# Attention tail: the last two units' value products with the exponentials as weights, two copies moved to ScalarE

## The chip, the cores and the metric

The kernel runs on the 8 cores of one Trainium2 chip, one program on every core, with no traffic between cores. Core b works on batch element b. The metric is the device time of the slowest core, in microseconds (us). The kernel before has a median of 49.96 us over 3 runs (49.93 to 50.12).

## The reference, cut to what matters

```python
x = x + xattn(layernorm(x), ctx, ctx, Wq, Wk, Wv, Wo)
x = x + moe_ffn(layernorm(x), Wg, ln_scale, ln_bias, W1, b1, W2, b2)

# xattn: 16 heads of 8 channels, 256 queries, 512 keys
attn = einsum('bhnc,bhlc->bhnl', qh * scale, kh)
attn = softmax(attn, axis=2)                 # over the queries n
attn = attn / sum(attn, axis=-1)             # then over the keys l
out = einsum('bhnl,bhlc->bhnc', attn, vh) @ Wo.T

# moe_ffn: 8 experts of 32 hidden channels; xhat is the normalised input
top1 = argmax(xt @ Wg.T)                     # one expert for each token
h = gelu((xhat * s_e + b_e) @ w1 + bb1); y += (top1 == e) * (h @ w2 + bb2)
```

The softmax runs over the queries. With the scores laid out as 128 keys by 256 queries, its sum is along a row, so ScalarE gives it with the exponential. The second normalisation, over the keys, is a division by a column of ones that is carried with the values.

## The kernel before, in words

A unit is one head and one block of 128 keys: 16 heads x 4 blocks = 64 units. For each, TensorE (PE) makes 128x256 scores, VectorE (DVE) their maximum over the row, ScalarE (ACT) the exponential `expd` and its row sum (L624). Two units share a PSUM bank, and four banks `scores0` to `scores3` (S[0] to S[3] in the code) go round. The values are weighed by the reciprocals of the sums (`v_hat`), and PE adds `v_hat`ᵀ·`expd` over the key blocks (L740). `v_hat` is the stationary operand there, 32 columns wide, and the 256 columns of `expd` stream past. The four heads of a group fall on four strips of 32 rows of the bank `o_acc`, so four units run side by side. Row 8 of a strip's slot holds the sum of the weights, by which the output is divided.

The 64 units are four groups of 16. Groups 0 to 2 are packed into one accumulation, copied (L461), transposed (L777) and normalised (L468, L470). The last group has an accumulation of its own. Its last eight units, 56 to 63, are weighed in pieces of 4, 2, 1 and 1 (`PIECES`, L480 to L484), each as soon as its exponentials are done.

The tail after the last exponential is a chain across engines. t is one of two blocks of 128 queries:

- DVE: reciprocal of unit 63's sum (L480), `v_hat` (L484). PE: its value product (L740).
- DVE copies `o_acc` to `o_sb` in two halves (L528), PE transposes them into `scores2` and `scores3` (L829), DVE makes reciprocals (L532) and products `o_n` (L536).
- PE transposes `o_n` (L836), ACT copies to `o_t` (L630), PE adds Wo·`o_t` to the residual x in `x2_bank(t)` (L841; the residual was put there by `start_x2`, L806). The same matmul gives the router's logits in 8 more columns.
- PE adds the hidden layer's product with `o_t` (L844) to one with x (`start_hidden`, L811).
- DVE: variance (L542 to L548); GpSimd (POOL): its power of -1/2 (L396); PE spreads it over partitions (L850). Meanwhile DVE finds the one-hot of the expert (L552 to L560) and PE transposes it (L854) and spreads it as masks (L860).
- DVE scales the hidden layer (`scale_hidden`, L567), with the copy `onehot_t` (L573) between t = 0 and t = 1; ACT makes the Gelu (L639), DVE masks it (L581), PE makes the second layer (L872) on top of the bias product of `onehot_t` (L867). ACT and DVE copy the two halves out, and a DMA stores each.

Every engine runs its instructions in the order written, and waits on semaphores. `keep_busy` (L651) issues bf16 matmuls on constants whose results nobody reads, at several places of the tail: 3 before the transposes of `o_n`, 5 before `x2`, 8 before the spreading. The one table load of ScalarE in the tail, for the Gelu, is set off by a one-element Gelu (L627) that stands right behind the exponentials.

Of the kernel before, what the change touches and what calls it, by code (L numbers as in the profile page):

```python
# [8 lines left out]
ACT = mybir.ActivationFunctionType  # L9
# [3 lines left out]
P = 128  # L13
D = 128
# [21 lines left out]
PIECES = (4, 2, 1, 1)  # L36
SHARED = GROUPS * HALVES - 1
# [8 lines left out]
BUSY = {"keys": 3, "normalise": 3, "copy_o_t": 5, "rstd": 8}  # L46
# [27 lines left out]
def cross_attention_moe(nc, x, query_in, key_in, value_in, ffn_in, b2_in, out):  # L74

    with ExitStack() as stack:  # L76
# [6 lines left out]
        def sem(name):  # L83
# [112 lines left out]
            "o_normed o_t_turned o_t_ready x2_ready "  # L196
# [10 lines left out]
        def x2_bank(t):  # L207

            return (Y, G)[t]

# [188 lines left out]
        def _(dve):  # L399
# [63 lines left out]
            def normalise():  # L463

                dve.wait_ge(s["o_turned"], 1)
                turned = G[:, 0:N].rearrange("p (t r) -> p t r", r=ROWS)[:, :, 0:PACKED * (C + 1)].rearrange(
                    "p t (i c) -> p t i c", c=C + 1)
                dve.reciprocal(recip_den[:, :, :], turned[:, :, :, C]).then_inc(s["den_ready"], 1)  # L468
                dve.wait_ge(s["den_ready"], 1)
                dve.tensor_tensor(o_n[:, :, :, 0:PACKED, :].rearrange("p t j i c -> p (t j) i c"), turned[:, :, :, 0:C],  # L470
                                  recip_den[:, :, :].unsqueeze(3).to_broadcast([P, NB * TILES, PACKED, C]),
                                  ALU.mult).then_inc(s["o_normed"], 1)
# [47 lines left out]
            for n, count in enumerate(PIECES):  # L520
                weigh_values(n, first, count)
                first += count
            normalise()

            dve.wait_ge(s["pv_done"], 2)
            for t in range(NB):
                cols = slice(t * P, (t + 1) * P)
                dve.tensor_copy(o_sb[:, cols], O[:, cols]).then_inc(s["o_copied"], 1)  # L528
            for t in range(NB):
                dve.wait_ge(s["o_turned"], 1 + t + 1)  # L530
                turned = S[2 + t][:, 0:P].rearrange("p (j r) -> p j r", j=TILES)
                dve.reciprocal(last_recip_den[:, t, :], turned[:, :, C]).then_inc(s["den_ready"], 1)  # L532
            for t in range(NB):
                turned = S[2 + t][:, 0:P].rearrange("p (j r) -> p j r", j=TILES)
# [3 lines left out]
                                  ALU.mult).then_inc(s["o_normed"], 1)  # L538

# [30 lines left out]
            for a in range(HB):  # L570
                scale_hidden(0, a)
            dve.wait_ge(s["onehot_turned"], 1)
            dve.tensor_copy(onehot_t[:, :], S[3][0:E, 0:N]).then_inc(s["onehot_t_ready"], 1)  # L573
            for a in range(HB):
                scale_hidden(1, a)
# [11 lines left out]
        def _(act):  # L587
# [38 lines left out]

            act.activation(warm[:, :], zero[:, :], ACT.Gelu)  # L627
            for t in range(NB):
                act.wait_ge(s["o_t_turned"], t + 1)
                act.activation(o_t[:, t * P:(t + 1) * P], (Z, O)[t][:, 0:P], ACT.Copy).then_inc(s["o_t_ready"], 1)  # L630
            for a in range(HB):
                act.wait_ge(s["hid_projected"], a + 1)
                act.activation(hid_raw[:, a, :], S[a][:, 0:N], ACT.Copy).then_inc(s["hid_raw_ready"], 1)  # L633
            act.wait_ge(s["hid_bias_ready"], 1)
# [12 lines left out]
        def _(pe):  # L647
# [89 lines left out]
            def unit_values(u):  # L737
# [3 lines left out]
                                 stop=(l == LB - 1 and i in (PACKED - 1, PACKED)), tile_position=(0, j * ROWS))  # L741
# [30 lines left out]

            def turn_o():
# [20 lines left out]
            after(TURN_O, turn_o)  # L794
            for b in range(PAIR):
# [9 lines left out]
            def start_x2(t):  # L805
                pe.matmul(x2_bank(t)[:, 0:D + E], x_t[:, t * P:(t + 1) * P], ident_logits[:, :], start=True, stop=False,  # L806
                          skip_group_check=True)

# [4 lines left out]

            first = LAST
            for n, count in enumerate(PIECES):
                if n < HB:
                    start_hidden(n)
# [5 lines left out]
            pe.wait_ge(s["wg_copied"], 1)  # L823
            pe.wait_ge(s["recip_ready"], SHARED)
            start_x2(0)
            pe.wait_ge(s["exps_done"], UNITS)
            for t in range(NB):
                pe.wait_ge(s["o_copied"], 1 + t + 1)
                pe.transpose(S[2 + t][:, 0:P], o_sb[:, t * P:(t + 1) * P], ident[:, :]).then_inc(s["o_turned"], 1)  # L829
            pe.wait_ge(s["o_normed"], 1)  # L830
            start_x2(1)
            pe.wait_ge(s["recip_ready"], SHARED + 1)
            keep_busy(Z, BUSY["normalise"])
            for t in range(NB):
                pe.wait_ge(s["o_normed"], 1 + t + 1)
                pe.transpose((Z, O)[t][:, 0:P], o_n[:, t, :, :, :].rearrange("p j i c -> p (j i c)"),  # L836
                             ident[:, :]).then_inc(s["o_t_turned"], 1)
            keep_busy(S[2], BUSY["copy_o_t"])
            for t in range(NB):
                pe.wait_ge(s["o_t_ready"], t + 1)  # L840
                pe.matmul(x2_bank(t)[:, 0:D + E], o_t[:, t * P:(t + 1) * P], wo_logits, start=False, stop=True,  # L841
                          skip_group_check=True).then_inc(s["x2_ready"], 1)
            for a in range(HB):
                pe.matmul(S[a][:, 0:N], w1_o[:, a * P:(a + 1) * P], o_t[:, :], start=False, stop=True,  # L844
# [4 lines left out]
            for t in range(NB):  # L849
                pe.matmul(rstd_bank(t)[:, 0:P], rstd2[:, t:t + 1].to_broadcast([P, P]), ident[:, :], start=True,  # L850
                          stop=True).then_inc(s["rstd2_spread"], 1)
            pe.wait_ge(s["onehot_ready"], 1)
            for t in range(NB):
                ins = pe.matmul(S[3][0:E, t * P:(t + 1) * P], onehot[:, t, :], ident_bf[:, :], start=True, stop=True)  # L854
            ins.then_inc(s["onehot_turned"], 1)
            for t in range(NB):
# [69 lines left out]
```

## Time and profile before

| | |
|---|---|
| median of the runs | 49.96 us (49.93 to 50.12) |
| the profiled execution's own time | 49.99 us |
| its span, first to last instruction, core 0 | 48.2 us (cores: 47.7 to 48.2) |
| PE, DVE, ACT, POOL busy | 42.1, 34.1, 36.3, 19.2 us |
| last exponential's sum read | ends 37.18 us |
| last copy out (L584) | starts 45.81 us |

The span is the slowest core's; 1.8 us of the profiled execution lie around it. The time axis of every row below begins at the first instruction of core 0. A busy TensorE is not one at its peak, since matmuls overlap and their ends are modelled. Idle time before an instruction names who released it. In the 40 slices of the page, ACT is full from about 10 us to 37 us, and in the last 11 us no engine is.

### The profile page before, as it was taken

To read this page: it belongs to the slowest core of one execution; us is meant where nothing else is said; L and a number is where in the kernel's file an instruction comes from. 1 tells how busy PE (TensorE), PEld (TensorE's weight loads), DVE (VectorE), ACT (ScalarE), POOL (GpSimd) and SP (SyncE) were. 2 spreads that over 40 slices of the span, in tenths; PEclk is the share of its full clock that TensorE was granted. 3 is DMA by queue.
4 is the path that set the end of the run, shared out by engine and by line. 5 is a ranking of instruction groups with operands and counts; after the bars stand their busy time and mean duration, and the time that the engine had idled before them with its cause. 6 is when DMAs were issued, how large, how long until landed. Compare 5 with 4: busy or idle time off the path is not lost.

```text
span 48.1 us, 1142 instructions; the slowest of 8 cores (47.7 to 48.2 us)
## 1 busy us (share of the span) xinstructions
PE 42.1 (87%) x346; PEld 28.8 (60%) x346; DVE 34.1 (71%) x98; ACT 36.3 (76%) x150; POOL 19.2 (40%) x48
## 2 busy tenths in 40 slices
PE   3999999789689699999999999699899999977900
PEld 3999895667478544388375454446533388765700
DVE  1033249899999996974997999978957852959420
ACT  0925266499999999999999999999999903609300
POOL 3875800799899892089028620300200000320000
PEclk9999999999999999999999999999999999999996
DMA  0393155002444322342210000000000000000021
GB/s 0 84 283 78 51 149 196 0 0 55 109 107 104 92 49 59 73 95 69 61 27 0 7 14 0 0 0 0 0 0 0 0 0 0 14 0 0 0 62 47
DMA packets 2134, 2.27 MB, mean 47 GB/s; under 512 B 456, under 2 KB 1616, under 8 KB 2128
## 3 DMA queue, kind: packets, MB, share of 16 engines
q1 hardware_dynamic: 1840, 2.06, 17.5%
q10 hardware_dynamic: 288, 0.13, 1.0%
q8 instruction: 3, 0.05, 0.4%
q14 instruction: 3, 0.02, 0.2%
HBM read 1.01 MB, written 0.13 MB: 24 GB/s over the span
## 4 chain that ended last, share of the span: by engine, by line
ACT 44%; PE 22%; issue 18%; DVE 8%; POOLq 2%; POOL 1%; DVEq 0%
ACT expd L624 43%; PE scores L651 7%; PE o_acc L740 2%; PE scores L656 2%; PE scores L732 2%; POOLq L76 2%; DVE neg_max L514 1%; PE mixed_too L676 1%; PE mixed_too L872 1%; DVE q_rows L429 1%; PE mixed L850 1%; PE mixed_too L867 1%; PE general L872 1%; DVE neg_max L508 1%; DVE q L425 1%
## 5 line engine op out<-in xcount | busy, mean ns | idle before, releaser
L624 ACT ACTIVATE expd<-scores,neg_max 128x256 f32<-128x256 f32 x63 | 27.0, 688 | 0.6 <-DVE neg_max L508 0.6
L624 ACT ACTIVATION_READ_ACCUMULATOR expd<-scores,neg_max 128x1 f32 x63 | 21.7, 394 | 0.0
L514 DVE TENSOR_REDUCE neg_max<-scores 128x2 f32<-128x512 f32 x31 | 20.1, 677 | 1.9 <-PE scores L732 1.7
L732 PE MATMUL scores<-q_block,k_rows 128*128 128x256 f32 x56 | 13.2, 325 | 1.6 <-ACT expd L624 1.1
L732 PEld LDWEIGHTS scores<-q_block,k_rows 128*128 128x128 f32 x56 | 8.4, 188 | 7.7 <-issue 7.3
L740 PE MATMUL o_acc<-expd,v_hat 128*32 128x256 f32 x128 | 10.1, 390 | 0.2 <-POOL v_hat L352 0.2
L317 POOL TENSOR_SCALAR q_block<-q_rows,key_pack 128x256 fp32r<-128x256 f32 x12 | 5.6, 478 | 3.1 <-DMA q_rows<-q_parts 3.0
L651 PE MATMUL scores<-const-bfloat16-1.0 128*128 128x128 bf16 x44 | 4.8, 285 | 0.8 <-PEq L919 0.8
L352 POOL TENSOR_TENSOR v_hat<-v_ones,recip_sum 128x72 f32<-128x72 f32 x7 | 2.2, 311 | 7.8 <-DVE recip_sum L456 7.8
L651 PEld LDWEIGHTS scores<-const-bfloat16-1.0 128*128 128x128 bf16 x44 | 4.3, 134 | 0.9 <-issue 0.7
L740 PEld LDWEIGHTS o_acc<-expd,v_hat 128*32 128x32 f32 x128 | 2.9, 108 | 3.1 <-DVE v_hat L484 0.9
L396 POOL TENSOR_TENSOR rstd<-var,minus_half 128x2 f32<-128x2 f32 x1 | 0.7, 705 | 7.4 <-DVE var L548 7.4
L639 ACT ACTIVATE hid<-hid_in,hid_bias 128x128 f32<-128x128 f32 x4 | 1.4, 393 | 1.2 <-DVE hid_in L567 1.2
L590 ACT ACT_TABLE_LOAD x1 | 1.3, 1283 | 1.2 <-PEq L919 1.2
L337 POOL TENSOR_SCALAR q_block<-q_rows,key_pack 128x256 fp32r<-128x256 f32 x2 | 0.9, 479 | 2.9 <-DVE q_rows L429 2.9
L405 DVE BATCH_NORM_STATS2 stats<-x_sb 128x6 f32<-128x128 f32 x2 | 0.5, 284 | 2.1 <-DMA x_sb<-x 2.1
L633 ACT ACTIVATE hid_raw<-scores 128x256 f32<-128x256 f32 x2 | 0.8, 383 | 1.1 <-PE scores L844 1.1
L732 PE MATMUL scores<-q_rows,k_rows 32*128 32x256 f32 x7 | 1.4, 321 | 0.2 <-DVE q_rows L429 0.2
L418 DVE SCALAR_TENSOR_TENSOR k_rows<-k_hi,key_pack,scores 128x256 fp32r<-128x256 f32 x1 | 0.5, 480 | 1.5 <-ACT k_hi L594 1.5
L732 PEld LDWEIGHTS scores<-q_rows,k_rows 32*128 32x128 f32 x7 | 1.0, 182 | 0.7 <-issue 0.6
L702 PE MATMUL o_acc<-wv_t,key_pack 128*128 128x128 f32 x8 | 1.3, 283 | 0.1
L345 POOL TENSOR_TENSOR k_parts<-k_all,k_parts 128x256 fp32r<-128x256 f32 x2 | 1.4, 730 | 0.0
(156 smaller groups left out, 65.8 us busy)
## 6 DMA issues: line engine op xcount, KB each, us to landing
k_rows<-k_parts SPq DMA_DIRECT2D x12, 64.0 KB, 2.0
ffn_pack<-ffn_in SPq DMA_DIRECT2D x1, 401.0 KB, 2.9
q_rows<-q_parts SPq DMA_DIRECT2D x8, 32.0 KB, 2.0
key_pack<-key_in SPq DMA_DIRECT2D x1, 197.5 KB, 2.5
x_sb<-x SPq DMA_DIRECT2D x1, 128.0 KB, 2.4
key_pack<-key_in SPq DMA_DIRECT2D x1, 128.0 KB, 3.9
wq_t<-query_in ACTq DMA_DIRECT2D x1, 64.0 KB, 2.6
wv_t<-value_in SPq DMA_DIRECT2D x1, 64.0 KB, 3.6
```

Source lines behind the costliest of these rows:

```text
L76: with ExitStack() as stack:
L317: pool.tensor_scalar(q_block[:, i - 1, j, :], q_rows[:, i - 1, :].bitcast(F32), of_head[:, j:j + 1], 1.0, ALU.mult, ALU.mult).then_inc(s[f ...
L345: pool.tensor_tensor(k_parts[:, 1, KEY_HALVES[n]], k_all[:, KEY_HALVES[n]], k_parts[:, 0, KEY_HALVES[n]].bitcast(F32), ALU.subtract).then_ ...
L352: pool.tensor_tensor(v_hat[:, half_units(i, half), slot(i)].rearrange("p (j b) c -> p j b c", b=PAIR), v_ones[:, half * PAIR:(half + 1) * ...
L514: dve.tensor_reduce(neg_max[:, m * PAIR:(m + 1) * PAIR], S[m % RING][:, :].rearrange("p (b n) -> p b n", b=PAIR), AX.X, ALU.max, negate=Tr ...
L590: act.activation(warm[:, :], zero[:, :], ACT.Exp)
L624: act.activation(expd[:, u, :], scores_of(u), ACT.Exp, bias=neg_max[:, u:u + 1], scale=1.0, accum_out=sum_of(u)).then_inc(s["exps_done"], 1)
L639: act.activation(hid[:, a, cols], hid_in[:, a, cols], ACT.Gelu, bias=hid_bias[:, a:a + 1], scale=1.0).then_inc(s["gelu_done"], 1)
L651: pe.matmul(bank[:, 0:P], busy, busy, start=True, stop=True)
L702: ins = pe.matmul(O[:, l * P:(l + 1) * P], ctx_t[:, l * P:(l + 1) * P], wv_t[:, :], start=True, stop=True)
L732: ins = pe.matmul(scores_of(m * PAIR + b), k, q, start=True, stop=True)
L740: return pe.matmul(O[j * ROWS:(j + 1) * ROWS, 0:N], v_hat[:, u, :], expd[:, u, :], start=(l == 0 and i in (0, PACKED)), stop=(l == LB - 1 ...
```

## The change

`TURNED` = 2. Units 62 and 63 no longer add to `o_acc`. Their products are made the other way round: `expd` (128 keys x 128 queries) is the stationary operand and the 9 used columns of `v_hat` stream, once for each t, so the result has queries on partitions: it is already transposed. It goes to the bank in which the transposed `o_sb` stands. The transpose of `o_sb` is now a plain matmul with the identity that adds to that same bank. So `o_sb` is copied after the first six of the last eight units, and not after all.

Besides: the copy to `o_sb` is on ACT, the copy `o_t` of t = 1 on DVE, the copy `onehot_t` on ACT ahead of the Gelus; the Gelu's table load stands behind the first `o_t` copy; the reciprocals of the packed groups stand behind the first piece on DVE; `start_x2(0)` stands before the last score-time products, `start_hidden(1)` behind the first L844 product; the fillers "normalise" (3) and "copy_o_t" (5) are gone, "rstd" has 6 in place of 8; and the one-hot's transposes stand between the two spreading matmuls.

```diff
-BUSY = {"keys": 3, "normalise": 3, "copy_o_t": 5, "rstd": 8}
+BUSY = {"keys": 3, "rstd": 6}
+        def turned_bank(t):
+            return (S[2], Z)[t]
+        def o_t_bank(t):
+            return (S[3], O)[t]
...
@@ DVE
                 weigh_values(n, first, count)
+                if n == 0:
+                    packed_recips()
                 first += count
-            normalise()
-            dve.wait_ge(s["pv_done"], 2)
-            for t in range(NB):
-                dve.tensor_copy(o_sb[:, cols], O[:, cols]).then_inc(s["o_copied"], 1)
-            for t in range(NB):
+            normalise_packed()
+            for t in range(NB):
                 dve.wait_ge(s["o_turned"], 1 + t + 1)
                 dve.reciprocal(last_recip_den[:, t, :], turned[:, :, C]).then_inc(s["den_ready"], 1)
-            for t in range(NB):
                 dve.wait_ge(s["den_ready"], 1 + t + 1)
                 dve.tensor_tensor(o_n[:, t, :, PACKED, :], ...
+            dve.wait_ge(s["o_t_turned"], 2)
+            dve.tensor_copy(o_t[:, P:N], o_t_bank(1)[:, 0:P]).then_inc(s["o_t1_ready"], 1)
...
@@ ACT
+            act.wait_ge(s["o_turned"], 1)
+            act.wait_ge(s["pv_done"], 2)
+            for t in range(NB):
+                act.activation(o_sb[:, cols], O[:, cols], ACT.Copy).then_inc(s["o_copied"], 1)
+            act.wait_ge(s["o_t_turned"], 1)
+            act.activation(o_t[:, 0:P], o_t_bank(0)[:, 0:P], ACT.Copy).then_inc(s["o_t0_ready"], 1)
             act.activation(warm[:, :], zero[:, :], ACT.Gelu)
-            for t in range(NB):
-                act.wait_ge(s["o_t_turned"], t + 1)
-                act.activation(o_t[:, t * P:(t + 1) * P], (Z, O)[t][:, 0:P], ACT.Copy)
             for a in range(HB):
                 act.activation(hid_raw[:, a, :], S[a][:, 0:N], ACT.Copy)
+            act.wait_ge(s["onehot_turned"], 1)
+            act.activation(onehot_t[:, :], S[3][0:E, 0:N], ACT.Copy)
...
@@ PE
+            def turned_values(u, t):
+                return pe.matmul(turned_bank(t)[:, j * ROWS:j * ROWS + C + 1], expd[:, u, t * P:(t + 1) * P],
+                                 v_hat[:, u, 0:C + 1], start=(u == UNITS - TURNED), stop=False, ...)
+            pe.wait_ge(s["last_v_hat_ready"], len(PIECES) - 1)
+            for t in range(NB):
+                turned_values(UNITS - 2, t)
             for t in range(NB):
                 pe.wait_ge(s["o_copied"], 1 + t + 1)
-                pe.transpose(S[2 + t][:, 0:P], o_sb[:, t * P:(t + 1) * P], ident[:, :])
+                pe.matmul(turned_bank(t)[:, 0:P], o_sb[:, t * P:(t + 1) * P], ident[:, :], start=False, ...)
+                pe.wait_ge(s["last_v_hat_ready"], len(PIECES))
+                turned_values(UNITS - 1, t).then_inc(s["o_turned"], 1)
```

The first place is PE's queue from unit 60 to `x2`, before. The names are output bank, then moving and stationary operand; 32x256 or 128x9 is the output.

```order
L740 MATMUL o_acc<-expd,v_hat 32x256 [waits last_v_hat_ready]
L740 MATMUL o_acc<-expd,v_hat 32x256
L740 MATMUL o_acc<-expd,v_hat 32x256 [waits last_v_hat_ready] x2
L806 MATMUL mixed_too<-ident_logits,x_t 128x136 [waits recip_ready,wg_copied]
L829 MATMUL scores<-ident_logits,o_sb 128x128 [waits o_copied,exps_done]
L829 MATMUL scores<-ident_logits,o_sb 128x128 [waits o_copied]
L806 MATMUL general<-ident_logits,x_t 128x136 [waits o_normed]
L651 MATMUL mixed<-const-bfloat16-1.0 128x128 [waits recip_ready]
L651 MATMUL mixed<-const-bfloat16-1.0 128x128 x2
L836 MATMUL mixed<-ident_logits,o_n 128x128 [waits o_normed]
L836 MATMUL o_acc<-ident_logits,o_n 128x128 [waits o_normed]
L651 MATMUL scores<-const-bfloat16-1.0 128x128 x5
```

The same place of PE's queue in the changed kernel (L833 are the turned products, L849 the turned `o_sb`, L789 `start_x2`, L861 `x2`):

```order
L753 MATMUL o_acc<-expd,v_hat 32x256 [waits last_v_hat_ready]
L753 MATMUL o_acc<-expd,v_hat 32x256
L833 MATMUL scores<-v_hat,expd 128x9 [waits last_v_hat_ready]
L833 MATMUL mixed<-v_hat,expd 128x9
L849 MATMUL scores<-ident_logits,o_sb 128x128 [waits o_copied]
L833 MATMUL scores<-v_hat,expd 128x9 [waits last_v_hat_ready]
L849 MATMUL mixed<-ident_logits,o_sb 128x128 [waits o_copied]
L833 MATMUL mixed<-v_hat,expd 128x9 [waits last_v_hat_ready]
L855 MATMUL scores<-ident_logits,o_n 128x128 [waits o_normed]
L789 MATMUL general<-ident_logits,x_t 128x136 [waits recip_ready,wg_copied]
L855 MATMUL o_acc<-ident_logits,o_n 128x128 [waits o_normed]
L861 MATMUL mixed_too<-ffn_pack,o_t 128x136 [waits o_t0_ready]
```

Two wide products became four narrow ones, two of them behind the turned `o_sb`, one after each half.

The second place is ACT's queue from the last exponential, before:

```order
L624 ACTIVATE expd,last_sum<-scores,neg_max 128x256
L627 ACT_TABLE_LOAD
L627 ACTIVATE warm<-zero 128x1
L630 ACTIVATE o_t<-mixed 128x128 [waits o_t_turned]
L630 ACTIVATE o_t<-o_acc 128x128 [waits o_t_turned]
L633 ACTIVATE hid_raw<-scores 128x256 [waits hid_projected] x2
L639 ACTIVATE hid<-hid_in,hid_bias 128x128 [waits hid_in_ready,hid_bias_ready]
```

and in the changed kernel:

```order
L631 ACTIVATE expd,last_sum<-scores,neg_max 128x256
L638 ACTIVATE o_sb<-o_acc 128x128 [waits pv_done,o_turned]
L638 ACTIVATE o_sb<-o_acc 128x128
L640 ACTIVATE o_t<-scores 128x128 [waits o_t_turned]
L641 ACT_TABLE_LOAD
L641 ACTIVATE warm<-zero 128x1
L644 ACTIVATE hid_raw<-scores 128x256 [waits hid_projected] x2
L646 ACTIVATE onehot_t<-scores 8x256 [waits onehot_turned]
L652 ACTIVATE hid<-hid_in,hid_bias 128x128 [waits hid_in_ready,hid_bias_ready]
```

The table load moved behind three copies, and a copy of the one-hot stands ahead of the Gelus.

## Rows read from the trace of the kernel before

**Rows 1.** The page, the chain that ended last: share of the span by engine

```profile
ACT 44%; PE 22%; issue 18%; DVE 8%; POOLq 2%; POOL 1%; DVEq 0%
```

**Rows 2.** Timeline to the copy `o_sb`: start us, us, engine, line, operation, [idle before <-releaser]

```profile
34.44 1.07 PE L740 MATMUL o_acc<-expd,v_hat 128*32 128x256 f32 x16 [0.16 <-POOL v_hat L352]
...
36.30 0.17 DVE L480 RECIPROCAL recip_sum<-last_sum 128x2 f32<-128x2 f32 x1 [0.50 <-ACT expd L624]
36.50 0.18 DVE L484 TENSOR_TENSOR v_hat<-v_ones,recip_sum 128x18 f32<-128x18 f32 x1
36.54 0.64 ACT L624 ACTIVATION_READ_ACCUMULATOR expd<-scores,neg_max 128x1 f32 x1
...
37.20 1.28 ACT L627 ACT_TABLE_LOAD   x1
...
37.27 0.99 PE L740 MATMUL o_acc<-expd,v_hat 128*32 128x256 f32 x8
37.41 0.17 DVE L484 TENSOR_TENSOR v_hat<-v_ones,recip_sum 128x9 f32<-128x9 f32 x1
...
38.29 0.49 DVE L528 COPY o_sb<-o_acc 128x128 f32<-128x128 f32 x2
38.49 0.20 ACT L627 ACTIVATE warm<-zero 128x1 f32<-128x1 f32 x1
```

**Rows 3.** Timeline from the transposes of `o_sb` to the second statistics

```profile
38.73 0.43 PE L829 MATMUL scores<-ident_logits,o_sb 128*128 128x128 f32 x2
...
39.07 0.32 DVE L532 RECIPROCAL last_recip_den<-scores 128x4 f32<-128x4 f32 x2 [0.29 <-PE scores L829]
...
39.30 0.31 DVE L536 TENSOR_TENSOR o_n<-scores,last_recip_den 128x32 f32<-128x32 f32 x2
...
39.53 0.33 PE L836 MATMUL mixed<-ident_logits,o_n 128*128 128x128 f32 x1
...
39.90 0.28 ACT L630 ACTIVATE o_t<-mixed 128x128 f32<-128x128 f32 x1 [1.21 <-PE mixed L836]
...
40.23 0.50 PE L841 MATMUL mixed_too<-ffn_pack,o_t 128*128 128x136 f32 x2
...
40.57 0.39 PE L841 MATMUL general<-ffn_pack,o_t 128*128 128x136 f32 x2
...
41.00 0.30 DVE L542 BATCH_NORM_STATS2 stats<-general 128x6 f32<-128x128 f32 x1
```

**Rows 4.** Timeline from the hidden layer's products to the spreading of rstd

```profile
40.80 1.03 PE L844 MATMUL scores<-o_t,w_o 128*128 128x256 f32 x4
...
41.43 0.81 ACT L633 ACTIVATE hid_raw<-scores 128x256 f32<-128x256 f32 x2 [1.08 <-PE scores L844]
...
41.66 0.63 PE L651 MATMUL scores<-const-bfloat16-1.0 128*128 128x128 bf16 x8
...
41.80 0.70 POOL L396 TENSOR_TENSOR rstd<-var,minus_half 128x2 f32<-128x2 f32 x1 [7.41 <-DVE var L548]
...
42.55 0.49 PE L850 MATMUL mixed<-ident_logits,rstd 128*128 128x128 f32 x2 [0.26 <-POOL rstd L396]
```

**Rows 5.** Timeline from the one-hot to the second layer

```profile
43.25 0.22 PE L854 MATMUL scores<-ident_bf,onehot 128*8 128x128 bf16 x1
...
43.46 1.38 ACT L639 ACTIVATE hid<-hid_in,hid_bias 128x128 f32<-128x128 f32 x4 [1.22 <-DVE hid_in L567]
43.51 0.41 DVE L573 COPY onehot_t<-scores 8x256 f32<-8x256 f32 x1
...
44.15 0.69 ACT L639 ACTIVATE hid<-hid_in,hid_bias 128x128 f32<-128x128 f32 x2
...
44.24 0.92 DVE L581 TENSOR_TENSOR hid_m<-hid,scores 128x128 f32<-128x128 f32 x4
...
45.16 0.61 PE L872 MATMUL general<-ffn_pack,hid_m 128*128 128x128 f32 x4
```

**Rows 6.** Stretches of core 3: PE, PEld, DVE, ACT, POOL busy, PEclk, DMA share, GB/s

```profile
46.50:47.00 0.50, 0.00 (x0) 0.00 (x0) 0.00 (x0) 0.00 (x0) 0.00 (x0) 0.50 0.47 134
```

More of the change, by code:

```diff
@@ L36 @@
 PIECES = (4, 2, 1, 1)
+TURNED = 2
 SHARED = GROUPS * HALVES - 1
@@ L568, in scale_hidden @@
                                   ALU.mult).then_inc(s["hid_in_ready"], 1)
[L570 to L575, printed above, removed]
+            for t in range(NB):
+                for a in range(HB):
+                    scale_hidden(t, a)
             dve.wait_ge(s["masks_spread"], 1)
@@ L771, in merge_wo, with start_x2 @@
                 pe.matmul(G[:, 0:E * H + E], wo, w1_c[:, :], start=True, stop=True).then_inc(s["wo_merged"], 1)
+            def start_x2(t):
+                pe.wait_ge(s["wg_copied"], 1)
+                pe.wait_ge(s["recip_ready"], SHARED)
+                pe.matmul(x2_bank(t)[:, 0:D + E], x_t[:, t * P:(t + 1) * P], ident_logits[:, :], start=True, stop=False,
+                          skip_group_check=True)
             def turn_o():
@@ L794, in _ @@
             after(TURN_O, turn_o)
+            after(BANKS - 1, start_x2, 0)
             for b in range(PAIR):
@@ L812, in start_hidden @@
                           skip_group_check=True)
+            def turned_values(u, t):
+                i, j, l = of_unit(u)
+                return pe.matmul(turned_bank(t)[:, j * ROWS:j * ROWS + C + 1], expd[:, u, t * P:(t + 1) * P],
+                                 v_hat[:, u, 0:C + 1], start=(u == UNITS - TURNED), stop=False, skip_group_check=True)
+            start_hidden(0)
             first = LAST
-            for n, count in enumerate(PIECES):
-                if n < HB:
-                    start_hidden(n)
+            for n, count in enumerate(PIECES[:-TURNED]):
                 pe.wait_ge(s["last_v_hat_ready"], n + 1)
@@ L822, in _ @@
             ins.then_inc(s["pv_done"], 1)
[L823 to L826, printed above, removed]
+            pe.wait_ge(s["last_v_hat_ready"], len(PIECES) - 1)
+            for t in range(NB):
+                turned_values(UNITS - 2, t)
             for t in range(NB):
                 pe.wait_ge(s["o_copied"], 1 + t + 1)
[L829 to L833, printed above, removed]
+                pe.matmul(turned_bank(t)[:, 0:P], o_sb[:, t * P:(t + 1) * P], ident[:, :], start=False, stop=False,
+                          skip_group_check=True)
+                pe.wait_ge(s["last_v_hat_ready"], len(PIECES))
+                turned_values(UNITS - 1, t).then_inc(s["o_turned"], 1)
             for t in range(NB):
                 pe.wait_ge(s["o_normed"], 1 + t + 1)
-                pe.transpose((Z, O)[t][:, 0:P], o_n[:, t, :, :, :].rearrange("p j i c -> p (j i c)"),
+                pe.transpose(o_t_bank(t)[:, 0:P], o_n[:, t, :, :, :].rearrange("p j i c -> p (j i c)"),
                              ident[:, :]).then_inc(s["o_t_turned"], 1)
-            keep_busy(S[2], BUSY["copy_o_t"])
+                if t == 0:
+                    start_x2(1)
             for t in range(NB):
-                pe.wait_ge(s["o_t_ready"], t + 1)
+                pe.wait_ge(s[f"o_t{t}_ready"], 1)
                 pe.matmul(x2_bank(t)[:, 0:D + E], o_t[:, t * P:(t + 1) * P], wo_logits, start=False, stop=True,
```

30 lines of the change are left out of this document (16 added, 14 removed).

## The prediction, made before the changed kernel was run

> **What bounds the kernel now.** I read four views in this order. First the slices of the page: ScalarE is full until 37 us, then nobody is. Then the chain of waits [rows 1]: ScalarE holds 44% of it, nearly all exponentials, and the change leaves those alone. So only the last 11 us can move. Then the timeline of that tail, instruction by instruction [rows 2 to 5], because the tail is one chain with little beside it. Last the stretches with the granted clock, for what happens when TensorE has less to do [rows 6].
>
> The chain of the tail, with times read off: the last sum's read ends 36.54 + 0.64 = 37.18, the last `v_hat` ends 37.41 + 0.17 = 37.58, its value product ends 37.27 + 0.99 = 38.26, the two copies to `o_sb` end 38.29 + 0.49 = 38.78 [rows 2]. The transposes end 38.73 + 0.43 = 39.16, the products `o_n` end 39.61, the second statistics start at 41.00 [rows 3]. POOL ends 42.50, spreading starts 42.55 [rows 4]. The last Gelu ends 43.46 + 1.38 = 44.84, the last mask product 45.16, the last second-layer product 45.77 [rows 5]. The copy out and the DMA behind that are not touched.
>
> **First term: from unit 63 to the second statistics.** Today a 256-column product, a copy and a transpose stand between `v_hat` and the first reciprocal: 39.07 - 37.58 = 1.49 us. After the change the product, and a narrow one, are all that depends on unit 63. But `o_sb` must still be copied and turned, and now waits for units 60 and 61. I build it step by step.
>
> - `v_hat` of units 60 and 61 ends 36.50 + 0.18 = 36.68 [rows 2]. A value product ends 0.68 after its `v_hat` (38.26 - 37.58); these two lie on different strips and run side by side: 37.36. ScalarE is free since 37.18.
> - ScalarE's copy of one half: 0.28 as its `o_t` copy [rows 3], with 0.04 for the handover (product ends 38.26, copy starts 38.29; `o_n` ends 39.49, transposition starts 39.53). So 37.40 to 37.68. The second half is done some 0.2 later, when TensorE is still at the first.
> - Unit 62's two turned products fit in 37.17 to 37.7, beside the copy. Cost nothing; at worst 0.1 of them is left over.
> - The turned `o_sb` is now a normal f32 matmul. The row nearest is `x2`: 0.50 from first load to end, and 40.96 - 40.73 = 0.23 for the next one behind it [rows 3]. So 37.73 to 38.23, then unit 63 for t = 0 at 38.46, the second half of `o_sb` at 38.69, unit 63 for t = 1 at 38.92.
> - No row shows a turned product. It loads 128 columns twice, like `x2`, but streams 9 instead of 136. Above: 0.23 each as `x2` if the loads pace it, and 0.50 each if a wait exposes the loads. Below: about 0.1, if only the stream counted (nothing below zero, it is added work in TensorE's queue). I take 0.23, since in the rows of `x2` loads and streams take turns at the same pace.
> - DVE: reciprocal to product 0.23 (39.07 to 39.30), a product about 0.18 [rows 3]. t = 0 ends at 38.92, t = 1: reciprocal 38.96, product 39.19 to 39.37.
> - Transpose of `o_n`, 0.33: 39.41 to 39.74. The `o_t` copy of t = 1 is on DVE, which is free: half of `o_sb` took it under 0.3 [rows 2], so 39.78 to 40.06. The `x2` of t = 0 has been started by then (its copy ends on ScalarE at about 39.6). `x2` of t = 1: 40.11 to 40.61. Statistics at 40.65, not 41.00.
>
> The term is -0.35 us. With turned products at 0.1 it is about -0.6; with two of them exposed it is +0.2 (38.92 + 0.54, less 0.35).
>
> **Edits at no cost, and their cover.** `start_x2(0)` moves before the value products of half (3,0), which wait for POOL until 34.44 [rows 2]; a 0.23 matmul fits in that wait. `packed_recips` (0.30) takes DVE's idle 0.50 before 36.30 [rows 2]. If that cover failed, the piece of units 60 and 61 would be late, and by it the first copy. The packed product moves to about 37.5 to 37.9, ahead of DVE's first wait. `start_hidden(1)` now stands between the two hidden products. Two such products take 1.03 [rows 4], so it adds some 0.43 to TensorE's queue, while two of the eight fillers (8 in 0.63) go and all else begins 0.35 earlier. The second hidden product ends near 41.9, its copy near 42.35. It is wanted at about 42.9. The fillers end near 42.2, where the spreading wants to start at 42.20: that is a cover of nearly nothing, and costs up to 0.1 if I am off.
>
> **The table load.** It starts at 37.20, 0.02 behind the last sum's read, and takes 1.28, with 0.20 for the dummy behind it [rows 2]. Today ScalarE then waits 1.21 for the transpose [rows 3], so the load is hidden. After the change it starts behind the first `o_t` copy: t = 0's product ends 38.92, transpose 38.96 to 39.29, copy 39.33 to 39.61, load 39.63 to 40.91, dummy to 41.11. The hidden layer's first product ends about 0.9 behind the start of the second `x2` (its own copy starts 41.43 today, and `x2` started 40.57 - 0.12), so 41.05. The load is hidden again, and is worth nothing either way.
>
> The Trainium skill, "ScalarE: Activation LUTs", section "What ACT_TABLE_LOAD costs", speaks against this: a switch of sets is put at 1283 ns of load and 1380 ns of drain, 2.66 us. The load's own time agrees with the row. The drain does not show here: the load begins 0.02 us behind the sum's read, and the dummy 0.01 behind the load.
>
> **Second term: the one-hot and the Gelus.** With the shift of 0.35, POOL ends at 42.15, and the first spreading lasts 42.20 to 42.69. The one-hot's two bf16 matmuls now come next. Today they end at 43.47, 0.20 behind the second spreading (43.04 + 0.23) [rows 4, 5]; so 42.89. ScalarE's copy of 256 columns takes 0.38 (two in 0.81, paced by TensorE) [rows 4]: 42.93 to 43.31. DVE's copy of 0.41 is gone from between the `hid_in` pairs [rows 5]. That is what held the last two Gelus back: DVE went straight from one instruction to the next. Now ScalarE paces: two Gelus of 0.39 take 0.69, so one each 0.30, with 0.09 of overlap [rows 5]. First Gelu 43.22, last 44.12 to 44.51, mask product to 44.83, its matmul 44.88 to 45.38 (0.50). Today that end is 45.77: -0.39 in all. The move of the one-hot so gives only 0.04 beyond the shift: the 0.41 gained on DVE is mostly spent on ScalarE. Bounds: nothing to pay if the copy ends before `hid_in`, then -0.15 more; +0.1 if the copy from PSUM to 8 rows takes longer than 0.38.
>
> **The sum.** 49.99 us for the profiled execution, less 0.39, is 49.60. That execution lies 0.03 above the median of 49.96, so 49.57 for the median, and I give 49.55. The likeliest case alone spans 49.2 to 49.75.
>
> **Rivals.**
> 1. *The gain is larger.* The narrow products cost 0.1 and not 0.23: the first term becomes -0.6, and the Gelus get -0.15 more. Together 49.99 - 0.79 = 49.2. For it: only 9 columns stream. Against it: the loads come in the same number.
> 2. *Nothing is gained.* Copy and turning of `o_sb` take the place of unit 63 as what ends last, or the fillers' end does. With `o_sb` 0.2 later (its first copy queued behind the waits on two semaphores) and the spreading 0.1 late: 49.9. For it: today 0.12 lies between the first `o_sb` half (38.58) and the load before the transpose.
> 3. *The table load drains.* The mechanism: the load keeps ScalarE until the hidden layer's copies, the one-hot copy and the Gelus are late. Room: it must have ended before about 42.1, so it would have to take 2.4 and more, not 1.28. At 2.66, the last Gelu is some 0.2 later and the time 49.8. The skill's drain, named above, would bring this. Against it: the two gaps of 0.02 and 0.01 [rows 2].
> 4. *Slower: TensorE's narrow products expose their loads.* Place: TensorE's queue from 37.7 to 39, where four dependent matmuls now stand behind each other. Each one waits for a semaphore of its own (copy, `v_hat`, copy). Price: 0.50 in place of 0.23 for three of them, +0.81, so 49.6 + 0.8 = 50.4. It decides from a mean of 0.36 each on (the term is then 0). Against it: at its turn each semaphore but the first has long come.
> 5. *Slower: the clock falls.* Eight fillers are gone just where TensorE streams 9 columns. On core 3 the granted clock is 0.50 (1.2 GHz of 2.4) soon after the last matmul [rows 6]. At half clock the three hidden products (0.43 each) and six fillers (0.05 each) would take 1.6 more; they stand ahead of the spreading and have no room, so all of it counts, and the second layer adds some 0.4 (four matmuls in 0.61). About 51.5 on the slowest core. Against it: hidden products and six fillers follow at once.
>
> **How the numbers follow.** Forecast 0.50, rival 1 0.17, rival 2 0.16, rival 3 0.03, rival 4 0.08, rival 5 0.06. 0.5% is 0.25 us, which is about what a measurement of this kernel can tell from no change. Faster by more than that (below 49.71): rival 1 whole and most of the forecast, 0.64. Within: rivals 2 and 3 and the rest of the forecast, 0.22. Slower: rivals 4 and 5, 0.14. The range takes in rivals 1 and 2, and stops short of rivals 4 and 5: 49.1 to 50.1.
>
> **What would show it.** In the changed kernel's timeline: the copy to `o_sb` starts at about 37.4; the turned products stand 0.2 apart or less; the first reciprocal of the last group at 38.5 instead of 39.07; the second statistics at 40.65; the table load begins near 39.6 and the hidden layer's first copy does not wait for it; the first Gelu starts where the one-hot copy ends. The prediction is wrong if the statistics start after 40.8, if ScalarE still loads its table when the hidden product is done, if the one-hot's copy takes more than 0.5, or if any core shows a granted clock under 1 between 37 and 45 us.

## The result, and the profile of the changed kernel

The changed kernel's median is 49.62 us (7 runs), against 49.99 us for the kernel before (7 runs). The ratio is 0.9915, with a 95% interval from 0.9887 to 0.9943. So the change takes 0.4 us off. The forecast was 49.55 us in a range from 49.1 to 50.1. Six more runs of the changed kernel, beside other kernels, gave 49.59 us and a ratio of 0.9895 (0.9862 to 0.9927). The medians include executions that one slower core lengthened (one of the seven here, four of the ten of the kernel with two fillers below); the ratios leave them out.

To compare tails without the start of the kernel, which differs from core to core, I measure from the end of the last exponential's sum read to the end of the last second-layer product. In the tables, "tail" is that distance, read off each of the eight cores.

| us after the last sum read | before | changed |
|---|---|---|
| first copy `o_sb` starts | 1.11 | 0.28 |
| first reciprocal of the last group | 1.89 | 1.26 |
| statistics of t = 1 start | 3.82 | 3.42 |
| first Gelu starts | 6.28 | 5.99 |
| tail | 8.58 to 8.59 | 8.14 to 8.16 |

The eight cores agree within 0.02 us in every line, so this measure tells apart what whole executions, up to 0.4 us from each other, cannot. The tail is 0.44 us shorter. In the profiled executions the time fell by 49.99 - 49.62 = 0.37.

The timeline of the changed kernel's slowest core, first part (columns as in [rows 2]; the last sum read ends at 37.21):

```profile
36.20 1.18 PE L753 MATMUL o_acc<-expd,v_hat 128*32 128x256 f32 x12
...
36.52 0.18 DVE L496 TENSOR_TENSOR v_hat<-v_ones,recip_sum 128x18 f32<-128x18 f32 x1
...
36.76 0.14 PEld L753 LDWEIGHTS o_acc<-expd,v_hat 128*32 128x32 f32 x4 [0.40 <-DVE v_hat L496]
...
36.98 0.17 DVE L496 TENSOR_TENSOR v_hat<-v_ones,recip_sum 128x9 f32<-128x9 f32 x1
...
37.31 0.30 PEld L833 LDWEIGHTS scores<-v_hat,expd 128*128 128x128 f32 x2 [0.41 <-DVE v_hat L496]
...
37.49 0.45 ACT L638 ACTIVATE o_sb<-o_acc 128x128 f32<-128x128 f32 x2 [0.29 <-PE o_acc L753]
...
37.53 0.30 PEld L833 LDWEIGHTS mixed<-v_hat,expd 128*128 128x128 f32 x2
...
37.82 0.30 PEld L849 LDWEIGHTS scores<-ident_logits,o_sb 128*128 128x128 f32 x2
...
38.04 0.30 PEld L833 LDWEIGHTS scores<-v_hat,expd 128*128 128x128 f32 x2
38.15 0.29 PE L833 MATMUL scores<-v_hat,expd 128*128 128x9 f32 x2
38.26 0.30 PEld L849 LDWEIGHTS mixed<-ident_logits,o_sb 128*128 128x128 f32 x2
...
38.47 0.18 DVE L542 RECIPROCAL last_recip_den<-scores 128x4 f32<-128x4 f32 x1 [0.60 <-PE scores L833]
38.48 0.30 PEld L833 LDWEIGHTS mixed<-v_hat,expd 128*128 128x128 f32 x2
38.59 0.29 PE L833 MATMUL mixed<-v_hat,expd 128*128 128x9 f32 x2
...
38.92 0.18 DVE L542 RECIPROCAL last_recip_den<-mixed 128x4 f32<-128x4 f32 x1
...
39.13 0.19 DVE L544 TENSOR_TENSOR o_n<-mixed,last_recip_den 128x32 f32<-128x32 f32 x1
...
39.30 0.28 ACT L640 ACTIVATE o_t<-scores 128x128 f32<-128x128 f32 x1 [1.36 <-PE scores L855]
...
39.59 1.28 ACT L641 ACT_TABLE_LOAD   x1
...
40.10 0.50 PE L861 MATMUL general<-ffn_pack,o_t 128*128 128x136 f32 x2
...
40.43 0.59 PE L866 MATMUL scores<-o_t,w_o 128*128 128x256 f32 x2
...
40.63 0.30 DVE L552 BATCH_NORM_STATS2 stats<-general 128x6 f32<-128x128 f32 x1 [0.17 <-PE general L861]
...
40.86 0.59 PE L827 MATMUL scores<-x_t,w_c 128*128 128x256 f32 x2
```

Read the weight loads (PEld) from 37.82 on: 37.82, 38.04, 38.26, 38.48. A product that streams 9 columns keeps TensorE's queue as long as one that streams 128, 0.22 us. Both load 128 columns twice, and as I read the rows it is these loads that set the pace; the hidden products load as much but stream 256 columns, and start 0.43 apart (40.43 and 40.86), so there it is the stream. The two reciprocals start at 38.47 and 38.92, each 0.03 to 0.04 behind the end of the queue's last matmul for its t (38.44 and 38.88). The one of t = 0 was at 39.07 in [rows 3].

The second part:

```profile
41.06 0.38 ACT L644 ACTIVATE hid_raw<-scores 128x256 f32<-128x256 f32 x1
...
41.73 0.51 PE L664 MATMUL scores<-const-bfloat16-1.0 128*128 128x128 bf16 x6
...
42.19 0.49 PE L872 MATMUL mixed<-ident_logits,rstd 128*128 128x128 f32 x2
...
42.92 0.37 ACT L646 ACTIVATE onehot_t<-scores 8x256 f32<-8x256 f32 x1 [0.61 <-PE scores L878]
43.20 1.26 ACT L652 ACTIVATE hid<-hid_in,hid_bias 128x128 f32<-128x128 f32 x4
...
43.74 1.04 DVE L588 TENSOR_TENSOR hid_m<-hid,scores 128x128 f32<-128x128 f32 x4
...
44.75 0.61 PE L897 MATMUL general<-ffn_pack,hid_m 128*128 128x128 f32 x4
```

The table load of 39.59 ends at 40.87, and the one-element Gelu behind it at 41.09. The hidden layer's copy starts at 41.06, 0.04 behind the end of its product (40.43 + 0.59): hidden, by little. The one-hot's copy runs from 42.92 to 43.29 and the four Gelus behind it take 1.26, one each 0.29 to 0.30, so ScalarE paces this part now, where VectorE did in [rows 5].

### The profile page after: what moved, and what is told of

The parts are those of the page before. It is cut to its first block, busy times and chain, and to the rows that moved or that the text cites. A ratio compares the mean times of both kernels' runs of the same rounds, so it can differ in the third digit from the quotient of the medians.

```text
span 47.7 us, 1135 instructions; the slowest of 8 cores (46.8 to 47.7 us)
## 1 busy us (share of the span) xinstructions
PE 41.9 (88%) x342; PEld 28.9 (60%) x342; DVE 33.9 (71%) x96; ACT 36.5 (77%) x152; POOL 19.2 (40%) x48
## 4 chain that ended last, share of the span: by engine, by line
ACT 45%; PE 30%; DMA 9%; DVE 7%; issue 3%; SPq 1%; DVEq 0%
ACT expd L631 44%; DMA key_pack<-key_in 9%; PE o_acc L753 7%; PE scores L745 3%; PE scores L827 2%; PE scores L866 2%; PE scores L669 1%; PE mixed_too L897 1%; DVE q_rows L438 1%; PE general L861 1%; PE general L897 1%; PE scores L833 1%; PE mixed L872 1%; PE general L796 1%; DVE o_sb L470 1%
## 5 line engine op out<-in xcount | busy, mean ns | idle before, releaser
L664 PE MATMUL scores<-const-bfloat16-1.0 128*128 128x128 bf16 x37 | 4.2, 295 | 0.8 <-PEq L944 0.8
L664 PEld LDWEIGHTS scores<-const-bfloat16-1.0 128*128 128x128 bf16 x37 | 3.7, 137 | 0.9 <-issue 0.7
```

The lines of the kernel that those rows point to most:

```text
L664: pe.matmul(bank[:, 0:P], busy, busy, start=True, stop=True)
```

## The experiments

### The narrow products: what they cost, and what stands behind them

Unit 63's two turned products left out.

```diff
-                pe.matmul(turned_bank(t)[:, 0:P], o_sb[...], ident, start=False, ...)
-                pe.wait_ge(s["last_v_hat_ready"], len(PIECES))
-                turned_values(UNITS - 1, t).then_inc(s["o_turned"], 1)
+                pe.matmul(turned_bank(t)[:, 0:P], o_sb[...], ident, start=False, ...).then_inc(s["o_turned"], 1)
```

> The changed kernel without unit 63's two turned products (its values are left out of the output). Theory A (VectorE's chain of reciprocal, product, reciprocal, product at 0.22 each takes over): the first reciprocal of the last group 0.12 earlier, the second product o_n 0.16 earlier, tail 7.97 to 8.0. Theory B (TensorE's queue of matmuls at 0.22 each is all that counts): two of them gone before the second product, so 0.34 to 0.44 earlier, tail 7.75. Rival 1 of the prediction (a narrow product costs 0.1): at most 0.1 to 0.2 earlier at both reciprocals.

Measured: 49.46 us (one execution), tail 7.93 to 7.94 on all cores, 0.22 shorter. The reciprocals of the slowest core (its last sum read ends at 37.20):

```profile
38.34 0.18 DVE L542 RECIPROCAL last_recip_den<-scores 128x4 f32<-128x4 f32 x1 [0.48 <-PE scores L849]
38.55 0.19 DVE L544 TENSOR_TENSOR o_n<-scores,last_recip_den 128x32 f32<-128x32 f32 x1
38.66 0.17 DVE L542 RECIPROCAL last_recip_den<-mixed 128x4 f32<-128x4 f32 x1
...
38.87 0.19 DVE L544 TENSOR_TENSOR o_n<-mixed,last_recip_den 128x32 f32<-128x32 f32 x1
```

The first reciprocal comes 0.12 earlier, the second product `o_n` 0.25 earlier (38.87 - 37.20 = 1.67 instead of 39.13 - 37.21 = 1.92). That lies between theories A (0.16) and B (0.34 to 0.44): the queue lets go of 0.44 and VectorE's own chain takes back a part of it, but less than I had reckoned, since the second reciprocal (38.66) does not wait for the first product's end (38.55 + 0.19). Rival 1 of the prediction had the narrow product at 0.1, and the weight loads above show 0.22.

### One unit turned instead of two

```diff
-TURNED = 2
+TURNED = 1
...
-            for t in range(NB):
-                turned_values(UNITS - 2, t)
```

In this kernel the first write to a turned bank no longer clears it, so its output is not the reference's; order and sizes of the instructions are as described.

> The changed kernel with TURNED = 1: unit 62 is added to o_acc as before, only unit 63 is turned. Theory (the copy to o_sb is what the tail waits for, and it starts when the last product into o_acc ends): the copy starts 0.45 later, at about 0.75 behind the last sum read instead of 0.28, and the tail is 8.55 to 8.6, all of the gain of the change gone. Rival (TensorE's queue of narrow products decides): two products fewer, tail 8.15 or less.

Measured: tail 8.58 on all cores, ratio 0.9992 (0.9965 to 1.002). Its slowest core:

```profile
37.23 0.14 PEld L753 LDWEIGHTS o_acc<-expd,v_hat 128*32 128x32 f32 x2 [0.30 <-DVE v_hat L496]
...
37.95 0.45 ACT L638 ACTIVATE o_sb<-o_acc 128x128 f32<-128x128 f32 x2 [0.72 <-PE o_acc L753]
```

The copy starts 0.71 behind the sum read instead of 0.28, and the whole tail follows by 0.43. Two narrow products fewer in TensorE's queue buy nothing. All the other edits of the change are in this kernel, so together, and with one unit turned, they are worth 0.01 us (8.59 - 8.58); of these the table load and the one-hot are undone by themselves below, and the fillers before the spreading taken away, but not the others. So turning only the last unit leaves the old time: the gain of this change lies in the distance between the last product into `o_acc` and the last exponential, which the second turned unit opens.

### Three units turned

```diff
-PIECES = (4, 2, 1, 1)
-TURNED = 2
+PIECES = (4, 1, 1, 1, 1)
+TURNED = 3
...
+            for n in range(TURNED - 1):
+                pe.wait_ge(s["last_v_hat_ready"], len(PIECES) - TURNED + 1 + n)
+                for t in range(NB):
+                    turned_values(UNITS - TURNED + n, t)
```

> The changed kernel with three units turned: pieces of 4, 1, 1, 1 and 1, of which the last three (units 61, 62, 63) are made with the exponentials stationary. Theory (the o_sb copy waits for the last product into o_acc, and ScalarE itself is free 0.28 earlier): the copy starts at about 0.05 behind the last sum read instead of 0.28, TensorE's queue of narrow products (two more at 0.22) then lets o_sb in about 0.14 earlier, tail 8.01 instead of 8.15, time 49.45. Rival (the two added products are paid in full): tail 8.15 to 8.35.

Measured: 51.13 us, ratio 1.0205 (1.0179 to 1.0231): slower than the kernel before. Both theories miss, the rival by less, and for two reasons. The first is seen on every core; core 3 as an example, whose last sum read ends at 37.05:

```profile
36.03 1.05 PE L753 MATMUL o_acc<-expd,v_hat 128*32 128x256 f32 x10
...
37.01 0.30 PEld L833 LDWEIGHTS scores<-v_hat,expd 128*128 128x128 f32 x2 [0.41 <-DVE v_hat L496]
...
37.18 0.45 ACT L638 ACTIVATE o_sb<-o_acc 128x128 f32<-128x128 f32 x2
...
37.90 0.30 PEld L850 LDWEIGHTS scores<-ident_logits,o_sb 128*128 128x128 f32 x2
...
38.55 0.18 DVE L542 RECIPROCAL last_recip_den<-scores 128x4 f32<-128x4 f32 x1 [0.84 <-PE scores L833]
```

Unit 60 lies on the same strip as a unit of the piece before it, so its product does not run beside the four but behind them. Together they last to 37.08 (ten matmuls, as the profile counts two for each product), and the copy starts 0.13 behind the sum read where the theory had 0.05. The first narrow product waits until 37.01, though its `v_hat` was ready at 36.54. Eight products then stand in a row at 0.22: the turned `o_sb` is loaded at 37.90, though its first half was copied some 0.4 earlier, and the first reciprocal comes 1.50 behind the sum read for 1.26. The tail is 8.38 to 8.42 on seven cores, 0.25 over the changed kernel's.

The second reason is on one core of eight in each of the four executions (cores 3, 5, 4 and 4). Stretches of core 3 in the profiled one, columns as in [rows 6]:

```profile
37.00:39.00 2.00, 1.96 (x17) 1.86 (x16) 0.97 (x5) 0.49 (x3) 0.00 (x0) 1.00 0.00 0
...
41.00:42.00 1.00, 1.00 (x4) 0.76 (x3) 0.97 (x8) 0.45 (x2) 0.33 (x1) 0.50 0.06 16
```

The granted clock is 0.50 (1.2 GHz) for some 3 us (the stretches on either side, 40 to 41 and 43 to 44 us, have means of 0.69 and 0.61). The hidden products, which then stand in front of everything, take nearly twice their time (1.06 for 0.59 us), and the tail of this core is 9.89. TensorE read as busy 1.96 of 2.00 us from 37 to 39, but six of its eight products there streamed only 9 columns. Core 7 did the same (1.98 of 2.00) and kept 1.00: such a stretch let the clock fall on one core, not on each.

The same kernel with six bf16 fillers of 128 columns behind its narrow products:

```diff
+            pe.wait_ge(s["last_v_hat_ready"], len(PIECES))
+            keep_busy(S[3], 6)
```

> The kernel with three units turned, with six bf16 fillers of 128 columns between its narrow products and the turned o_sb. Without them one core of eight fell to clock 0.5 in each of four executions and the time was 51.1 us, with a tail of 8.4 on the seven others. Theory (a stretch of TensorE that is all weight loads and 9-column streams lets the clock fall, though it reads as busy): clock full on all cores up to the last matmul, tail 8.41 + 0.33 = 8.75 on all, time 50.2. Rival (the fall has another cause): one core at 0.965 again, time 51 or more.

Measured: 50.24 us, ratio 1.004 (1.0009 to 1.0072), tails 8.69 to 8.74 on all cores. In ten executions no core's mean clock was under 0.986, where a fall gave 0.965. The fillers cost the tail 0.3 and bring the time down by 0.9. So what TensorE does in that stretch decides whether the clock falls here, since nothing else was edited. Whether it is the narrow streams themselves, no run shows.

### The table load where it stood before

```diff
             act.wait_ge(s["o_turned"], 1)
+            act.activation(warm[:, :], zero[:, :], ACT.Gelu)      # ahead of the o_sb copies
...
-            act.activation(warm[:, :], zero[:, :], ACT.Gelu)      # behind the first o_t copy
```

> The changed kernel with ScalarE's Gelu table load ahead of the copies to o_sb, where it stood before. Theory (1.28 us of load and 0.20 of dummy stand in front of the copies): the first copy starts at 1.50 behind the last sum read instead of 0.28, tail 9.3 to 9.4, time 50.8. Rival (other waits cover most of the load): tail under 8.9.

Measured: 52.04 us (one execution). On core 7 the tail is 9.27, next to the theory's 9.3; on the seven others 10.18 to 10.56. TensorE on core 1, whose wait before the turned `o_sb` is the first row; under it the stretches 38 to 39 and 41 to 42 us:

```profile
38.90 0.30 PEld L849 LDWEIGHTS scores<-ident_logits,o_sb 128*128 128x128 f32 x2 [1.10 <-ACT o_sb L639]
...
38.00:39.00 1.00, 0.10 (x1) 0.10 (x1) 0.00 (x0) 0.99 (x4) 0.00 (x0) 1.00 0.00 0
...
41.00:42.00 1.00, 1.00 (x5) 1.00 (x5) 0.42 (x2) 0.00 (x0) 0.00 (x0) 0.50 0.00 0
```

The load makes TensorE idle for 1.0 us, the clock then falls to half, and the products of `x2` and of the hidden layer pay. To tell this from some cost of the load's place by itself, I filled the gap with 20 bf16 matmuls:

```diff
                 turned_values(UNITS - 2, t)
+            pe.wait_ge(s["last_v_hat_ready"], len(PIECES))
+            keep_busy(S[3], 20)
```

> The kernel with the table load ahead of the o_sb copies, with 20 bf16 fillers on TensorE between unit 62's turned products and the turned o_sb, where it sat idle for 1.0 us. In the run without them seven cores fell to clock 0.5 and had tails of 10.2 to 10.6, and the one that did not had 9.27. Theory (the idle stretch lets the clock fall): clock 1.00 on all cores, tail 9.27 to 9.35 on all. Rival (something else, such as the late table, costs the second microsecond): tails of 10 and more in spite of a clock of 1.00.

Measured: 50.74 us (one execution), tails 9.26 to 9.28 on all eight cores, and the same stretch of core 1 at full clock:

```profile
41.00:42.00 1.00, 1.00 (x7) 0.89 (x7) 0.80 (x7) 0.27 (x1) 0.00 (x0) 1.00 0.00 0
```

So the place of the load is worth 9.27 - 8.15 = 1.12 us by itself, and up to 1.3 more by the clock. Moving it behind the first `o_t` copy is not a side edit: without it the change would have been slower than the kernel before.

### The one-hot's copy back on VectorE

```diff
+            dve.wait_ge(s["onehot_turned"], 1)                    # between the hid_in pairs
+            dve.tensor_copy(onehot_t[:, :], S[3][0:E, 0:N])
-            act.activation(onehot_t[:, :], S[3][0:E, 0:N], ACT.Copy)
...
-            spread_rstd(1)                                        # behind the one-hot's transposes
+            spread_rstd(1)                                        # ahead of them
```

> The changed kernel with the one-hot part undone: the copy onehot_t is on VectorE again between the two pairs of hid_in, and both spreading matmuls come before the one-hot's. I measure the tail from the end of the last exponential's sum read to the end of the last second-layer product: 8.59 us before, 8.15 after the change. Theory (the move gives nearly nothing, because ScalarE's Gelus at 0.30 each take over): tail 8.19, time within 0.1 us of the changed kernel's 49.6. Rival (the move carries a good part of the gain): tail 8.30 or more, time 49.75 or more.

Measured: 49.72 us, ratio 0.9916 (0.9883 to 0.995), tail 8.19 to 8.21. Its slowest core, whose last sum read ends at 37.27:

```profile
43.16 1.38 ACT L653 ACTIVATE hid<-hid_in,hid_bias 128x128 f32<-128x128 f32 x4 [0.79 <-DVE hid_in L577]
43.21 0.41 DVE L583 COPY onehot_t<-scores 8x256 f32<-8x256 f32 x1
```

The first Gelu starts 0.10 earlier (5.89), but the four take 1.38 instead of 1.26. The move of the one-hot is worth 0.05 us of the 0.44.

### The fillers, and the length of TensorE's program

```diff
-BUSY = {"keys": 3, "rstd": 6}
+BUSY = {"keys": 3, "rstd": 0}
```

> The changed kernel without the six fillers before the spreading. Theory (the chain leaves TensorE no gap long enough to matter, and fillers that end when the spreading starts cost nothing): granted clock 1.00 on all cores up to the last matmul, tail 8.10 to 8.15. Rival (the fillers hold the clock): on some cores the clock reads 0.5 after 42 us, their tail is 8.6 or more.

Measured: tail 8.15 to 8.17, clock full on all cores up to the last matmul of the profiled execution, as the theory had it. (In another of the four, one core's mean clock was 0.975, lower than on any core of the changed kernel, 0.985; what it cost there no row shows.) But the time is 50.15 us, ratio 1.002 (0.9983 to 1.0058), and not 49.6. The half microsecond is outside the span. Here is each execution's time less the span of its longest core, which is on record to 0.1 us:

| | PE matmuls | time less longest span, us |
|---|---|---|
| before (11 runs beside this one) | 346 | 1.77 to 1.87 |
| changed (6 runs beside this one) | 342 | 1.76 to 1.85 |
| no fillers (4) | 336 | 1.99 to 2.90 |
| six fillers at the very end (10) | 342 | 1.82 to 1.91 |
| two fillers (10) | 338 | 1.76 to 1.89 |

What differs in the profile is a load of instructions. The stretch 40 to 41 us of the changed kernel's core 1, and the queue of instruction loads (packets, MB, share) and the same stretch on core 3 of the kernel without fillers:

```profile
40.00:41.00 1.00, 1.00 (x7) 0.78 (x6) 0.97 (x8) 0.66 (x3) 0.34 (x1) 1.00 0.07 16
```

```profile
q8 instruction: 2, 0.03, 0.3%
...
40.00:41.00 1.00, 1.00 (x6) 0.87 (x6) 0.71 (x5) 0.99 (x2) 0.00 (x0) 1.00 0.00 0
...
49.00:49.50 0.50, 0.00 (x0) 0.00 (x0) 0.00 (x0) 0.00 (x0) 0.00 (x0) 0.50 0.11 33
```

The 16 GB/s in the first row is the third load on that queue, 16 KB; no data moves then. Every core of the changed kernel has it between 40 and 42 us. Without fillers six of eight cores do not have it within the span at all, and two have it after 43 us. On five of the six it stands in the trace behind the span, 1.0 to 1.7 us after the core's last instruction: the last row above is that of core 3, whose span ends at 47.8 (33 GB/s over 0.5 us are again 16 KB). Two kernels tell whether the fillers' place or their number does this.

Six fillers behind the last second-layer product, none before the spreading:

```diff
-BUSY = {"keys": 3, "rstd": 6}
+BUSY = {"keys": 3, "rstd": 0}
...
                 ins.then_inc(s["y_projected"], 1)
+            keep_busy(S[0], 6)
```

> The changed kernel with its six fillers behind the last second-layer product and none before the spreading, so that TensorE's program is as long as the changed kernel's (342 matmuls in the profile). Without any fillers the time was 50.15 us with an unchanged tail of 8.15; what grew was the part outside the span (2.0 to 2.9 us for 1.8), and the profile counted 2 in place of 3 loads of instructions on one queue. Theory (the length of TensorE's program decides when the last load of instructions is made, and a missing one is paid outside the span): 3 loads, 1.8 us outside the span, tail 8.15, time 49.6. Rival (the fillers' place before the spreading matters): 2 loads or 2.0 us and more outside the span, time 50.0 or more.

Measured: 49.63 us, ratio 0.9929 (0.9894 to 0.9964), three loads on every core, the last between 43 and 45 us, and 1.82 to 1.91 us outside the span.

Two fillers (`"rstd": 2`):

> The changed kernel with 2 fillers before the spreading instead of 6 (338 matmuls in the profile, as many as in the kernel without unit 63, which had 3 loads of instructions and 1.86 us outside the span). Theory (a step at a certain program length): 3 loads, 1.8 us outside the span, time 49.6, as with 6. Rival (each filler counts): 2.0 us and more outside the span, time between 49.8 and 50.1.

Measured: 49.75 us, ratio 0.9925 (0.9887 to 0.9963), so by the ratio as fast as the changed kernel, with three loads, most between 42 and 43 us, and 1.76 to 1.89 us outside the span. So the step lies between 336 and 338 matmuls. The Trainium skill, "Runtime: NRT & Kernel Launch", section "Instruction fetch mechanics", says that an engine's program is fetched in blocks of 16 KiB while it runs, mostly hidden. The size agrees with the row. In the kernel without fillers it does not look hidden: 0.2 to 1.1 us more lie outside the span, and the one profiled execution has two loads in place of three within the span of six cores. That the load is of TensorE's program is inferred from its moving with the number and place of TensorE's matmuls alone, and that the end of the execution waits for it, from the five kernels of the table and the load seen behind the span; no row names either.

### The changed kernel again

> The changed kernel itself once more, for a comparison on the same chip with the three-unit version. Both theories: tail 8.15, time 49.55 to 49.65.

Measured: 49.59 us, tail 8.15 to 8.16 on all cores.

No experiment gave a version that beats the changed kernel: the tail without unit 63's products is shorter, but they are needed.

## Why the prediction was right, point by point

- **Copy to `o_sb`**: predicted 0.22 behind the last sum read (37.40), measured 0.28. The product of units 60 and 61 did end 0.68 behind its `v_hat`, but the handover to ScalarE took 0.11 where I had put 0.04. This step missed by 0.06.
- **Unit 62 beside the copy**: predicted to be done at 37.7 with 0.1 left over at worst. Its loads started at 37.31 and not at 37.17, while TensorE was still streaming units 60 and 61 (to 37.38), so its queue was free just when the first half of `o_sb` was copied. Copy and queue arrive together at 37.82 (predicted 37.73), 0.06 late seen from the last sum read, whose end is 37.21 here and 37.18 in the prediction.
- **The unseen operation**: a narrow product was taken at 0.23, between bounds of 0.1 and 0.50. It is 0.22. The choice by the nearest row, that of `x2`, was right, and the rows fit its reason, that the loads pace it. Rival 1 (0.1) and rival 4 (0.50) fell at the same four rows.
- **First term**: predicted -0.35 at the second statistics, measured 3.42 - 3.82 = -0.40. Seen from the last sum read I had put them at 40.65 - 37.18 = 3.47. The 0.05 between comes mostly from two misses of opposite sign: the queue started 0.06 late, but from there the last narrow product ended 1.06 later (38.88 - 37.82) where I had 1.19 (38.92 - 37.73), because it ends 0.40 behind its own load (38.48), where the sum has the 0.50 of `x2`. That the two nearly cancel is luck.
- **Edits at no cost**: `start_x2(0)` did push the value products of half (3,0) from 34.44 to 34.57, where I had it fit in the wait. The 0.13 was still there at the first of the last pieces (36.20, and 36.07 before), and cost nothing, since the loads of units 60 and 61 wait for their own `v_hat`, which ends at 36.70, and start at 36.76. The fillers ended at 42.24, and the spreading started at 42.19: the cover of nearly nothing held. With that, and with the turned `o_sb` 0.06 late and not 0.2, rival 2 fell. With fewer fillers the tail is the same, so they were not what it waited for.
- **Table load**: predicted 39.63 to 40.91, measured 39.59 to 40.87. It begins 0.01 behind the copy's end, and no drain shows, so rival 3 did not come, and the rule of the Trainium skill ("ScalarE: Activation LUTs", "What ACT_TABLE_LOAD costs") that adds 1380 ns to a switch is not what this kernel pays.
- **One-hot and Gelus**: predicted copy 42.93 to 43.31, first Gelu 43.22, end of the last product 45.38. Measured 42.92 to 43.29, 43.20 and 45.36; seen from the last sum read that is 0.04 to 0.05 earlier than predicted, the same 0.05 as in the first term. The move was put at 0.04 beyond the shift; undoing it cost 0.05.
- **Sum**: a gain of 0.39 predicted, 0.44 measured in the tail, 0.37 in the medians.
- **Rival 5**, the clock, did not come here: it reads 1.00 on all eight cores from 37 to 45 us. But I judged it too lightly. I had named the right stretch and the right payer, the hidden products, and put 1.6 us on them; a fallen core paid 1.5 in the kernel with three units. The 0.4 more that I had put on the second layer did not come there, since the clock was back at 1.00 from 44 us on. What I did not see is how near it stood: two more narrow products, or 1.0 us of idle time, were enough. Dropping fillers "at no cost" I had checked against TensorE's queue alone. With the six others gone as well it would have cost some 0.5 us outside the span, for which the prediction has no term.

## What to carry to other kernels

At the end of a reduction, look for what waits for the last unit and what waits only for the earlier ones, and put the copy and the transpose on the second list. How many units to split off is decided by TensorE's queue: here one was too few, three too many, because a product with 128 stationary columns costs 0.22 us with 9 streamed columns as with 128. A table load belongs where ScalarE waits anyway, and its cost is not only its 1.28 us but also what TensorE's idling behind it does to the clock: compare the cores, one by one, for granted clock and for the length of the same stretch.

## What the hardware showed that I had not expected

- The clock fell to 0.50 on one core of eight after a stretch in which TensorE read as 98% busy, six of its eight products streaming 9 columns (three units turned), and on seven of eight after 1.0 us of idle time. In both, fillers of 128 bf16 columns in that stretch kept it full on all eight.
- Six matmuls fewer made the execution some 0.5 us longer with the same tail: the last 16 KB of instructions, by inference TensorE's, were then loaded some 3 us later (two cores) or not within the span (six), on five of these 1.0 to 1.7 us behind the core's last instruction, and 1.99 to 2.90 us lay outside the span for 1.8.
- The tail has the same length within 0.02 us on all eight cores, before and after the change, while their spans differ by up to 1.5 us. What differs is the start: in the changed kernel's profiled execution the first exponential begins at 8.6 to 9.6 us, and from there to the last sum read it is 27.56 to 27.67 us on each core.
